# First cross attention: softmax division and input scaling moved from VectorE to ScalarE

**Profiler page.** The page is one execution under the profiler, slowest core; times in us unless marked ns, Lnnn a source line. Parts: engine busy times, 40 slices in busy tenths (PEclk is TensorE's granted clock), DMA queues, the critical chain, the costliest instruction groups (busy, mean ns, idle before and its releaser), DMA issues. The chain is left out here.

```text
span 1888.3 us, 24205 instructions
## 1 busy us (share of the span) xinstructions
PE 1609.7 (85%) x7591; PEld 1179.5 (62%) x7626; DVE 1118.4 (59%) x2878; ACT 721.7 (38%) x1736; POOL 771.8 (41%) x901
## 2 busy tenths in 40 slices
PE   8899588988898986899967888788888887869997
PEld 7788377767777775465634566566566566734745
DVE  4887478888887874433235666656666745533231
ACT  4556265656565662211013344344334333311010
POOL 4984346565555543001024454554554532200101
PEclk9999799999999997999978999989999998779999
DMA  9334552232222302500030000000000004000000
GB/s 311 147 157 179 238 231 90 90 112 112 90 90 112 112 23 79 213 1 0 0 135 1 1 1 1 1 1 1 1 1 1 1 1 147 1 1 0 1 0 23
DMA packets 37134, 127.71 MB, mean 68 GB/s; under 512 B 6064, under 2 KB 22704, under 8 KB 24336
## 3 DMA queue, kind: packets, MB, share of 16 engines
q1 hardware_dynamic: 37008, 126.17, 17.8%
HBM read 104.14 MB, written 22.02 MB: 67 GB/s over the span
## 5 line engine op out<-in xcount | busy, mean ns | idle before, releaser
L126 POOL TENSOR_TENSOR x_and_work<-x_and_work 128x512 f32<-128x512 f32 x20 | 22.4, 1122 | 484.2 <-DVE x_and_work L118 483.6
L1646 PE MATMUL ps<-big,x_and_work 128*128 128x512 f32 x384 | 205.4, 662 | 4.4 <-DVE x_and_work L1933 4.4
L1671 PE MATMUL ps<-consts,x_and_work 128*128 128x128 f32 x532 | 87.3, 286 | 96.9 <-DVE x_and_work L1989 43.5
L1444 POOL TENSOR_TENSOR x_and_work<-x_and_work,consts 128x4 f32<-128x4 f32 x88 | 89.5, 1022 | 178.2 <-DVE x_and_work L1325 177.6
L1671 PEld LDWEIGHTS ps<-consts,x_and_work 128*128 128x128 f32 x532 | 62.5, 145 | 139.0 <-DVE x_and_work L1989 60.8
L684 PE MATMUL ps<-x_and_work,side 128*128 128x512 f32 (+1 forms) x272 | 135.2, 621 | 7.6 <-DVE x_and_work L887 7.6
L783 ACT ACTIVATE x_and_work<-ps 128x512 f32<-128x512 f32 (+1 forms) x68 | 40.5, 597 | 256.2 <-PE ps L684 256.2
L885 DVE TENSOR_TENSOR x_and_work<-ps,x_and_work 128x512 f32<-128x512 f32 (+1 forms) x66 | 45.6, 691 | 148.3 <-PE ps L702 76.0
L690 PE MATMUL ps<-x_and_work,side 128*128 128x512 f32 (+1 forms) x272 | 129.0, 597 | 0.0
L710 PE MATMUL ps<-big,x_and_work 128*128 128x256 f32 (+1 forms) x544 | 125.5, 388 | 0.0
L1121 PE MATMUL ps<-ring,xq 128*128 128x512 f32 x384 | 119.2, 442 | 7.2 <-issue 5.9
(11 more groups left out here) (325 smaller groups left out, 4178.7 us busy)
## 6 DMA issues: line engine op xcount, KB each, us to landing
ring<-blocks SPq DMA_DIRECT2D x48, 1024.0 KB, 5.0
blocks<-ring SPq DMA_DIRECT2D x20, 1024.0 KB, 3.9
wproj<-blocks SPq DMA_DIRECT2D x8, 1024.0 KB, 12.4
side<-in_f_wg SPq DMA_DIRECT2D x2, 2112.0 KB, 9.4
side<-in_f_wu SPq DMA_DIRECT2D x2, 2112.0 KB, 11.1
big<-in_b_wproj SPq DMA_DIRECT2D x1, 4096.0 KB, 29.0
big<-in_f_wd SPq DMA_DIRECT2D x2, 2048.0 KB, 16.5
big<-in_b_wq SPq DMA_DIRECT2D x1, 2048.0 KB, 13.1
```

The source lines that it names most:

```text
L1444: nc.gpsimd.tensor_tensor(rr[:, i % 2, :], ss[:, i % 2, :], g.minus_half[0:P, 0:HG], ALU.pow).then_inc(rr_ready, 1)
L1646: last = nc.tensor.matmul(ps[:, PJ_BANK[u % 2], :], xT[:, b % 2, c, t * P:(t + 1) * P], wt[:, c, cols], start=c == 0, stop=c == HC - 1)
L1671: last = nc.tensor.transpose(ps[:, BANK[n % 2], a * P:(a + 1) * P], tile, ident)
```

**Timings so far.**

| what | value |
|---|---|
| time, median of 3 runs | 1891.97 us (1886.1 to 1893.27) |
| profiled execution, time / span | 1889.87 us / 1888.3 us |
| mean granted TensorE clock | 0.938 |
| whole span busy: PE / DVE / ACT / POOL | 85% / 59% / 38% / 41% |
| 250 to 725 us (the slots of this stage): PE busy | 420.49 us of 475.00, clock 0.99 |

**Computes.**

```python
def _gqa(q, k, v):
    scores = jnp.einsum('bsghd,btgd->bghst', q, k) / sqrt(d)
    p = jax.nn.softmax(scores, axis=-1)
    return jnp.einsum('bghst,btgd->bsghd', p, v)
ln_out = _ln(hidden_states, ln_w, ln_b)
q  = _ln(_fp8_linear_pertensor(ln_out, wq,  wq_scale,  q_in_scale))
k  = _ln(_fp8_linear_pertensor(ln_out, wk,  wk_scale,  k_in_scale))
v  =     _fp8_linear_pertensor(ln_out, wv,  wv_scale,  v_in_scale)
core = _gqa(q, k, v)                       # over 256 tokens
qx = _ln(_fp8_linear_pertensor(ln_out, wqx, wqx_scale, qx_in_scale))
xout = _gqa(qx, kx, vx)                    # over 64 condition rows
catq = _div_clamp_fp8(concat([core, xout]), proj_smooth)
out = catq @ wproj.T * (proj_in_scale * proj_w_scale)
# _fp8_linear_pertensor divides its input by in_scale, clamps it and rounds it to fp8
```

**Patch.** In c slots VectorE keeps only the reciprocal of the row sums; ScalarE multiplies the weights by it in two activations of 128x256 with a per-partition scale, at the head of its next slot. The multiplication of the layer-normed inputs by 1/in_scale moves from VectorE to ScalarE, too. VectorE's division step (the whole of it in x slots, the reciprocal in c slots) moves from behind the norming of heads and the maxima to the head of its slot. One semaphore for divided weights becomes two, one for each kind, counted by `of_kind`.

```diff
+    def of_kind(slot):
+        kinds = [task[0] for task in tasks]
+        kind = kinds[slot % NTASK]
+        return slot // NTASK * kinds.count(kind) + kinds[:slot % NTASK + 1].count(kind)
...
             def probs_turn(slot):
                 kind, h = tasks[slot % NTASK]
-                pe.wait_ge(pn_ready, slot + 1)
+                pe.wait_ge(pc_ready if kind == "c" else px_ready, of_kind(slot))
...
+            def normalise(slot):                                  # ScalarE
+                act.wait_ge(rs_ready, of_kind(slot))
+                for t in range(NT):
+                    cols = slice(t * S, (t + 1) * S)
+                    last = nc.scalar.activation(pr[:, slot % 2, cols], pr[:, slot % 2, cols], ACT.Copy,
+                                                scale=rs[:, slot % 2, t:t + 1])
+                last.then_inc(pc_ready, 1)
+
+            def input_scaled(b, kind):
+                j, i = SOURCES.index(kind), inputs.index((b, kind))
+                act.wait_ge(ring_out, out(b, "z", 0))
+                if i >= 2:
+                    earlier = inputs[i - 2]
+                    act.wait_ge(xq_ready[SOURCES.index(earlier[1])], earlier[0] + 1)
+                for c in range(HC):
+                    last = nc.scalar.activation(yin[:, i % 2, c * S:(c + 1) * S], lnT[:, c, :], ACT.Copy,
+                                                scale=g.b_ins[:, j, c:c + 1])
+                last.then_inc(yin_ready, 1)
...
             for slot in range(FIRST, NSLOT + 3):                  # ScalarE
+                if 0 <= slot - 1 < NSLOT and tasks[(slot - 1) % NTASK][0] == "c":
+                    normalise(slot - 1)
                 for n in left(slot):
                     leave(n)
+                if slot < 0:
+                    for e in inputs_at(slot - 1):
+                        input_scaled(*e)
                 if 0 <= slot - 2 < NSLOT:
                     probs_turned(slot - 2)
...
                 if pair_at(slot - 2) is not None:
                     context(slot - 2, pair_at(slot - 2))
+                if 0 <= slot < NSLOT:
+                    for e in inputs_at(slot):
+                        input_scaled(*e)
...
             def normalise(slot):                                  # VectorE
                 j = slot % 2
                 dve.wait_ge(p_ready, slot + 1)
                 if tasks[slot % NTASK][0] == "c":
-                    rows, sums = pr[:, j, :].rearrange("p (t k) -> p t k", t=NT), rs[:, j, 0:NT]
-                else:
-                    rows, sums = pr[:, j, 0:S].rearrange("p (a k) -> p a k", k=SC), rs[:, j, 0:4]
-                    after(nc.vector.tensor_reduce(sums, rows, AX_X, ALU.add))
+                    nc.vector.reciprocal(rs[:, j, 0:NT], rs[:, j, 0:NT]).then_inc(rs_ready, 1)
+                    return
+                rows, sums = pr[:, j, 0:S].rearrange("p (a k) -> p a k", k=SC), rs[:, j, 0:4]
+                after(nc.vector.tensor_reduce(sums, rows, AX_X, ALU.add))
                 after(nc.vector.reciprocal(sums, sums))
                 nc.vector.tensor_tensor(rows, rows, sums.unsqueeze(2).to_broadcast(rows.shape),
-                                        ALU.mult).then_inc(pn_ready, 1)
+                                        ALU.mult).then_inc(px_ready, 1)
...
             def input_step(b, kind):
                 j, i = SOURCES.index(kind), inputs.index((b, kind))
-                dve.wait_ge(ring_out, out(b, "z", 0))
-                if i >= 2:
-                    before = inputs[i - 2]
-                    dve.wait_ge(xq_ready[SOURCES.index(before[1])], before[0] + 1)
-                for c in range(HC):
-                    last = nc.vector.tensor_scalar(yin[:, i % 2, c * S:(c + 1) * S], lnT[:, c, :],
-                                                   g.b_ins[:, j, c:c + 1], None, ALU.mult)
-                after(last)
+                dve.wait_ge(yin_ready, i + 1)
                 fp8_step(nc, after, yin[:, i % 2], step_in[:, i % 2]).then_inc(step_ready[j], 1)
...
             for slot in range(FIRST, NSLOT + 3):                  # VectorE
                 b, n = slot // NTASK, slot % NTASK
+                if 0 <= slot - 1 < NSLOT:
+                    normalise(slot - 1)
                 for u in begun(slot - 1):
                     if u in norm_of:
                         unit_normed(u)
                 if 0 <= slot < NSLOT:
                     maxima(slot)
-                if 0 <= slot - 1 < NSLOT:
-                    normalise(slot - 1)
```

More of the change, by code:

```diff
@@ L964, in xattn0 @@
         "b_pj b_ring_out b_sq b_ms b_rr b_qn b_tq")
-    sc_ps, sm_ready, p_ready, pn_ready, pt_ps, pt_ready, o_ps = g.sems(
-        "b_sc b_sm b_p b_pn b_pt_ps b_pt b_o")
+    sc_ps, sm_ready, p_ready, pt_ps, pt_ready, o_ps = g.sems("b_sc b_sm b_p b_pt_ps b_pt b_o")
+    rs_ready, pc_ready, px_ready, yin_ready = g.sems("b_rs b_pc b_px b_yin")
     yq_ready, ym_ready, cq_ready, cq_used, var_ready, room_free = g.sems("b_yq b_ym b_cq b_cq_used b_var b_room")
```

**After the run.** Slower: a run takes 1.1% more time than it did.

The changed kernel takes 1911.4 us (median of 4 runs, 1908.29 to 1914.73) against 1892.4 us on the same chip, a ratio of 1.0108 (95% interval 1.008 to 1.0136): slower by 1.1%, some 19 to 20 us. The profiled execution of it took 1908.29 us with a span of 1906.7 us, against a span of 1888.3 us before.

What follows compares the result with a forecast made beforehand. The prediction took TensorE as the busiest engine in the first cross attention, idling behind VectorE's in-order queue. Its terms, -49.6 + 21 + 8 = -20.6 us, rounded to 20, gave 1872 us, range 1857 to 1891.

Steps and rivals of the forecast that it cites:

- The gain: First cross attention: nearly all of TensorE's 49.6 us of waits for rounded context, divided weights and normed heads would go.
- The first cost: Second slot of each group of six: TensorE waits 1.3 us for the turned-weights copy, 16 times, 21 us.
- The second cost: Third slot of each group: ScalarE's copies that free PSUM banks come about 0.5 us later, 8 us in all.
- The way to the other side: ScalarE serial queue in all 64 token slots, 0.98 us each, 63 us against 49.6 gained: 1905 us; chance of slower 0.14.

**Why the prediction was wrong.**

The main cause of the measured slowdown: by the change ScalarE waits for a reciprocal at the head of its slot, and VectorE reaches that reciprocal only behind its input step; until then ScalarE doesn't copy finished heads out of PSUM, and TensorE has no bank for its next projection. It costs most in the six slots of 95 that follow the input steps of k and qx: they grew from 34.52 to 53.05 us in sum, by 18.5 us, where the whole stage grew by 20.3. Six more slots, behind a layer norm's statistics and the input step of v, grew from 29.2 to 34.3 us in the same way. With the reciprocal put ahead of statistics and input step, and nothing else changed, the two sums were 32.2 and 26.6 us, and the kernel took 1881.06 us, 0.45% less than the kernel before, instead of 1911.4 us, 1.1% more. In the stage that is 28.0 us won back.

I forecast 1872 us, faster, with 1857 to 1891 as the range. Point by point:

- **The gain: nearly all of TensorE's 49.6 us of waits for VectorE's late work would go.** Only two thirds did. Over the stage's slots the waits for the rounded context (20.4 us) and for divided weights (17.3) are gone, 37.7 us; that for normed heads rose from 12.8 to 18.2 us, 5.4 the other way. The change puts VectorE's division of an x slot, which stays whole on VectorE, ahead of the norming of heads, and the rise stands in the slots behind such a division alone. With the division left on VectorE in its old place and only the input scaling moved, this wait was 10.5 us; with only the division changed, 20.4. No run put the x division alone back.
- **The first cost: in the second slot of each group of six TensorE would wait 1.3 us for the turned weights, 21 us in all.** Right in mechanism and nearly in size: 15 waits, 17.8 us. With ScalarE's copies scaled by a constant, which wait for no reciprocal, the same wait was 7.0 us.
- **The second cost: in the third slot of each group ScalarE's copies that free banks would come 0.5 us later, 8 us in all.** This is the step that failed: the term was mis-sized. TensorE's wait for those copies is 18.0 us, and it isn't spread over the 16 groups: the third slots behind an input step, six of them, have 2.6 to 2.8 us each, one other has 1.5, nine have none. In those six, VectorE's queue ahead of the reciprocal holds 3 us more. Another 10.0 us are waits of token heads' products for turned weights, 7.3 of them in the six slots behind the statistics and the input step of v, which stand ahead of a reciprocal, too; with the reciprocal moved ahead those 7.3 us were gone. I had read the 0.5 us from a group without an input step in its token slots and multiplied it by 16. I had counted the input step only as work that leaves VectorE (15.5 us), never as work that stands ahead of something.
- **The clock was no term of my sum.** Half of the loss, 9.7 of 20.3 us, is the same matmuls taking longer: in a slot that I followed, a stall of 2.71 us was followed by a stretch at a mean granted clock of 0.62, and two groups of matmuls took 2.07 and 1.81 us, where the kernel before has 1.09 and 1.24. With the reciprocal moved ahead, 8.3 us of this came back.
- **The way to the other side that I named (1905 us)** had ScalarE as serial queue, with 0.98 us on TensorE's path in all 64 token slots. The direction and nearly the time are what was measured, but by luck: the loss stands in twelve slots and in the clock, and with every copy still on ScalarE and the reciprocal merely taken earlier the kernel took 1881.06 us. With the copies scaled by a constant and waiting for no reciprocal (the weights then are not divided by their sums, and each copy takes 426 ns instead of 507) it took 1869.07 us, 1.0% less than before. That lies near my forecast, but shows no more than that most of the gain was there; how much the shorter copies gave is open.
- **The input scaling** was not the loss. Moved alone, it took 1882.1 us, 0.4% less than before; left on VectorE, with the division alone moved, the kernel took 1912.31 us, 1.3% more, as slow as with both.

One thing stays open: what of the 12 us between 1881 and 1869 could be won by taking the reciprocal ahead of the clamp of the context as well. It wasn't tried, and a part of the 12 us may be the shorter copies.

**What to carry to other kernels.**

When an operation is split so that a tiny part stays on the old engine and the large part moves, the new engine inherits the old one's queue: look at what stands ahead of the tiny part in every kind of slot, the rare ones above all, and put it as early as its own input allows. A term read from one period of a loop holds only for the periods that look like it; sort the slots by kind before multiplying. Moving a step to the head of a queue has its price for whatever it overtakes, here the norming of heads. And price a stall of some microseconds on TensorE above its own length, with what the matmuls behind it may lose by the clock.

**What the runs showed of the hardware.**

- A stall of 2.71 us on a TensorE that was otherwise busy (1.03 of 3.70 us busy in that stretch) was followed by 3.66 us at a mean granted clock of 0.62 and 3.00 us at 0.90. I had not expected the level to fall for so short a pause. It doesn't fall after every one: in the kernel before, two stalls of 2.49 and 2.50 us stand in like slots of two batches, and the output projection behind them took 1.18 us in the one and 2.06 in the other. Stalls of 1.0 us in the second slots left the matmuls behind them nearly at their old length (1.13 against 1.03 us for four).
- Some of VectorE's instructions are longer when they start under one of GpSimd's 128x512 tensor operations: the AND of the input step took 1.22 us with such an operation of 1.15 us under way, and 0.29 without. Its mean went from 298 to 969 ns by the change, because 9 of the 12 now fall into GpSimd's rounding of the context and none did before. The f32 multiplication of 128x512 by the reciprocals, in the kernel before, took 0.69 us alone, and under GpSimd 1.33 us in the median and 1.52 at most. VectorE's reductions from SBUF to SBUF were not longer: 671 to 687 ns for 128x512 in either case. The Trainium skill, "GPSIMD Engine Reference", Specifications, says that GpSimd's SBUF interfaces are shared with VectorE, with contention for VectorE's instructions in a 2-port mode or with two SBUF inputs; the trace agrees, with the multiplication's two durations and the reductions' one. In which mode the AND ran no trace here shows.
- ScalarE's copies from SBUF to SBUF (mean 507 ns for 256 columns) showed no such spread: 491 to 511 ns for those that start under one of GpSimd's 128x512 operations, 492 to 542 for the others.
- The same copy with a constant as its scale took 426 ns (399 to 441) instead of 507 (491 to 542) with a scale for each partition.
